# Products of the own stage in pairs with rings of six buffers, and another order of the first lead steps

## The diff under test

- The first eight fills of the lead stage take states 0 and 1 on channel groups 0 and 1, then both states on groups 2 and 3; before, it was state 0 on all four groups, then state 1. The transposes of groups 2 and 3 are issued one step later, and warm-up transposes stand before some of them. ScalarE waits for the sums of delta by group during the first 12 steps.
- The own products are made two at a time, in one instruction of 128x1024 (one of 128x512 in the two halves), nearly all by GpSimd; VectorE keeps one single product and the last pair. The rings hh and pp have six buffers instead of four, in place that the lead stage has left free.
- Five states instead of four are filled by a diagonal; all five diagonals are made before the first product, in buffers of their own.
- The gathers run up to six steps behind the fills, and half of the skip products (x times D_param) come ahead of the first gather.

```diff
-    WARM_UP, WARM_DELTA, WARM_FFN = 24, 28, 26
+    WARM_UP, WARM_FFN = 24, 26
...
-    BY_PE = [(n, a) for n in LEAD_DIAG for a in range(ND)]
+    BY_PE = [(n, a) for half in (0, 2) for n in (0, 1) for a in (half, half + 1)]
+    BY_PE += [(n, a) for n in LEAD_DIAG[2:] for a in range(ND)]
...
-    OWN_DIAG = [3, 6, 9, 12]
+    OWN_DIAG = [2, 5, 8, 10, 13]
...
-    PROD_BY_DVE = list(range(6, STEPS - SPLIT, 8)) + [SECOND - 3, SECOND - 1, RUNS - 1]
+    units = [(r, 2, 'pool') for r in range(0, STEPS - SPLIT, 2)]
+    for j, count, engine in [(0, 2, 'pool'), (2, 2, 'pool'), (4, 2, 'pool'), (6, 1, 'pool'), (7, 1, 'dve'),
+                             (8, 2, 'pool'), (10, 2, 'pool'), (12, 2, 'pool'), (14, 2, 'dve')]:
+        units.append((STEPS - SPLIT + j, count, engine))
...
-
-    BEHIND = 3
+    DSUM_KNOWN = 12
+
+    BEHIND = 6
+    RING = 6
+    GATHERED_BY = {SECOND: SECOND - 4, SECOND + 1: SECOND - 2, SECOND + 2: SECOND, SECOND + 3: SECOND, SECOND + 4: SECOND,
+                   SECOND + 5: SECOND + 2, SECOND + 6: SECOND + 2, SECOND + 7: SECOND + 4}
...
+        pe_lead_dut=3, warm_delta=28, warm_dut1=10, warm_dut2=0, warm_dut3=10,
...
-        dg = sb("dg", [P, 2, NT, P])
+        dg_more = sb("dg_more", [P, 2, NT, P])
+        dg = [delta[:, LEAD, j].rearrange("p (t q) -> p t q", t=NT) for j in range(ND)] + [dg_more[:, 0], dg_more[:, 1]]
...
+        more = ut[:, LEAD]
+        hh_pairs = [hh[:, 0:2], hh[:, 2:4], more[:, 0:2]]
+        pp_pairs = [pp[:, 0:2], pp[:, 2:4], more[:, 2:4]]
         st6 = sb("st6", [P, 2, NT, 6])
...
+        prod_of = []
+        for first, count, engine in units:
+            before = sum(1 for u in units if u[0] < first and u[2] == engine)
+            prod_of += [(prod_dve if engine == 'dve' else prod_pool, before + 1)] * count
+
+        def hh_of(r):
+            return hh_pairs[r % RING // 2][:, r % 2]
+
+        def pp_of(r):
+            return pp_pairs[r % RING // 2][:, r % 2]
+
+        def product_operands(first, count):
+            s, lo, hi = runs[first]
+            n = s // ND
+            per = NS // CG
+            at, wide = first % RING // 2, slice(first % 2, first % 2 + count)
+            rows = cb[:, n // per, n % per * CH + lo:n % per * CH + hi].unsqueeze(1).to_broadcast([P, count, hi - lo])
+            return pp_pairs[at][:, wide, lo:hi], hh_pairs[at][:, wide, lo:hi], rows
...
-                    if c == OWN and j >= 2:
-
-                        pool.wait_ge(fill_done, last_fill_of_diag[j - 2] + 1)
-                    nc.gpsimd.tensor_tensor(lead_dg[:, j] if c == LEAD else dg[:, j % 2], ident[:, :].unsqueeze(1).to_broadcast([P, NT, P]),
+                    if c == OWN:
+
+                        pool.wait_ge(dsum_ready, ND)
+                    nc.gpsimd.tensor_tensor(lead_dg[:, j] if c == LEAD else dg[j], ident[:, :].unsqueeze(1).to_broadcast([P, NT, P]),
                                             bt[:, c, :, n:n + 1].to_broadcast([P, NT, P]), ALU.mult).then_inc(dg_ready, 1)
...
-                def product(r):
-                    s, lo, hi = runs[r]
-                    n = s // ND
-                    per = NS // CG
-                    if r == min(q for q in PROD_BY_POOL if runs[q][0] // (ND * per) == n // per):
-                        pool.wait_ge(cb_in[n // per], 16)
-                    pool.wait_ge(step_done, STEPS + r + 1)
-                    if r >= 4:
-
-                        pool.wait_ge(gather_done, r - 3)
-                    nc.gpsimd.tensor_tensor(pp[:, r % 4, lo:hi], hh[:, r % 4, lo:hi],
-                                            cb[:, n // per, n % per * CH + lo:n % per * CH + hi], ALU.mult).then_inc(prod_pool, 1)
-
-                for r in range(RUNS):
-                    for j, n in enumerate(OWN_DIAG):
-                        if r == n * ND - 10:
-                            diagonal(OWN, j, n)
-                    if r in PROD_BY_POOL:
-                        product(r)
+                for j, n in enumerate(OWN_DIAG):
+                    diagonal(OWN, j, n)
+
+                def product(first, count):
+                    last = first + count - 1
+                    pool.wait_ge(cb_in[runs[first][0] // ND // (NS // CG)], 16)
+                    pool.wait_ge(step_done, STEPS + last + 1)
+                    if last >= RING:
+
+                        pool.wait_ge(gather_done, last - RING + 1)
+                    out, state, rows = product_operands(first, count)
+                    nc.gpsimd.tensor_tensor(out, state, rows, ALU.mult).then_inc(prod_pool, 1)
+
+                for first, count, engine in units:
+                    if engine == 'pool':
+                        product(first, count)
...
-                    if i < ND:
+                    if i < DSUM_KNOWN:
                         act.wait_ge(dsum_ready, a + 1)
-                    elif i == ND:
-                        act.wait_ge(dsum_ready, ND)
...
-                    nc.scalar.activation(ut[:, LEAD].rearrange("p a t -> p (a t)"), raw[k], ACT.Abs,
+                    nc.scalar.activation(dut[:, LEAD].rearrange("p t d -> p (t d)"), raw[k], ACT.Abs,
...
                 def lead_dut(a):
-                    pe.wait_ge(du_ready, a + 1)

                     pe.wait_ge(bt_ready, 1)
                     if a == 0:
@@ -926,6 +948,9 @@
                         pe.wait_ge(corr_ready, 2)
                     if a >= 2:
                         pe.wait_ge(dut_ready, a - 1)
+                    if a > 0:
+                        keep_warm(y[:, a % 2], AT[f"warm_dut{a}"])
+                    pe.wait_ge(du_ready, a + 1)
                     for t in range(NT):
                         i = nc.tensor.transpose(y[:, a % 2, t * P:(t + 1) * P], work[LEAD][:, a * CH + t * P:a * CH + (t + 1) * P], ident[:, :])
                     i.then_inc(dut_full, 1)
...
                     pe.wait_ge(dg_ready, c * len(LEAD_DIAG) + j + 1)
-                    if f < ND:
...
-                    t, a = divmod(q, ND)
+                    a, t = divmod(q, NT)
                     if q == 0:
                         pe.wait_ge(skip_dg_ready, 1)
+                        pe.wait_ge(dut_ready, ND + PAIRS)
                     i = nc.tensor.matmul(y[:, t, a * P:(a + 1) * P], ut[:, OWN, a, t * P:(t + 1) * P],
-                                         skip_dg[:, a], start=False, stop=False, skip_group_check=True)
+                                         skip_dg[:, a], start=(a == 0), stop=False, skip_group_check=True)
...
+                        i = nc.tensor.matmul(y[:, t, a * P:(a + 1) * P], pp_of(r)[:, t * P:(t + 1) * P],
+                                             ident[:, :], is_transpose=True, start=False,
...
+                keep_warm(y[:, 1], AT["warm_delta"])
                 lead_dut(0)
...
-                    if i == 2:
+                    if i == AT["pe_lead_dut"]:
                         lead_dut(2)
                         lead_dut(3)
...
+                gathered = [0]
+
+                def gather_behind(r):
+                    while gathered[0] < GATHERED_BY.get(r, r - BEHIND + 1):
+                        gather(gathered[0])
+                        gathered[0] += 1
+
                 for r in range(SECOND + EARLY + 2):
                     make_fill(r)
-                    if r >= BEHIND:
-                        gather(r - BEHIND)
-                    if SKIP_FROM <= r < SKIP_FROM + NT * ND:
-                        skip(r - SKIP_FROM)
+                    if r == 3:
+                        for q in range(SKIP_FIRST * NT):
+                            skip(q)
+                    gather_behind(r)
+                    if SKIP_FROM <= r < SKIP_FROM + (ND - SKIP_FIRST) * NT:
+                        skip(SKIP_FIRST * NT + r - SKIP_FROM)
...
-                gather(SECOND + EARLY + 2 - BEHIND)
                 make_fill(SECOND + EARLY + 2)
+                gather_behind(SECOND + EARLY + 2)
                 transpose_x(0)
-                r = SECOND + EARLY + 3
-                while r < RUNS:
-                    gather(r - BEHIND)
+                for r in range(SECOND + EARLY + 3, RUNS):
                     make_fill(r)
-                    r += 1
-                gather(RUNS - BEHIND)
+                    gather_behind(r)
                 z(0, 0)
-                for r in range(RUNS - BEHIND + 1, RUNS):
+                for r in range(SECOND + 4, RUNS):
                     gather(r)
                 z(0, 1)
...
-                def product(r):
-                    s, lo, hi = runs[r]
-                    n = s // ND
-                    per = NS // CG
-                    dve.wait_ge(cb_in[n // per], 16)
-                    dve.wait_ge(step_done, STEPS + r + 1)
-
-                    dve.wait_ge(gather_done, r - 3)
-                    nc.vector.tensor_tensor(pp[:, r % 4, lo:hi], hh[:, r % 4, lo:hi],
-                                            cb[:, n // per, n % per * CH + lo:n % per * CH + hi], ALU.mult).then_inc(prod_dve, 1)
```

(49 more changed lines are left out.)

## The program it belongs to

```python
def attn(x, W_xproj, W_dt, b_dt, A_log, D_param):     # x: (4, 1024, 512), layer-normalised
    x_dbl = einsum('bld,ed->ble', x, W_xproj)
    dlt, Bm, Cm = x_dbl[..., :64], x_dbl[..., 64:80], x_dbl[..., 80:]
    delta = softplus(einsum('blr,dr->bld', dlt, W_dt) + b_dt)
    A = -exp(A_log)                                    # 512 channels x 16 states
    # for every position: h = exp(delta * A) * h + delta * Bm * x ;  y = sum over states of h * Cm
    y = selective_scan(x, delta, A, Bm, Cm)
    return y + x * D_param

def ffn(x, w_fc, w_proj):                              # ternary weights, activations quantised to 8 bits
    return bitlinear(gelu(bitlinear(x, w_fc)), w_proj)

x = x + attn(layernorm(x), ...)
x = x + ffn(layernorm(x), w_fc, w_proj)
```

## Baseline

| what | value |
| --- | --- |
| time, median of 3 runs | 253.88 us (253.83 to 253.89) |
| time of the profiled execution | 253.99 us |
| its span on the slowest core | 252.2 us |
| PE busy | 227.1 us (90%) |
| DVE (VectorE) busy | 210.8 us (84%) |
| ACT (ScalarE) busy | 197.8 us (78%) |
| POOL (GpSimd) busy | 144.7 us (57%) |

### Its profile

How to read it: one execution, slowest core, us unless ns; L and a number is a source line. 1 busy time by engine, 2 the same in 40 slices (tenths; PEclk the granted TensorE clock), 3 DMA queues, 4 the chain that set the end, 5 groups by cost and what they waited for, 6 DMA issues and landing times.

```text
span 252.2 us, 4545 instructions; the slowest of 8 cores (249.4 to 252.2 us)
## 1 busy us (share of the span) xinstructions
PE 227.1 (90%) x1574; PEld 178.9 (71%) x1574; DVE 210.8 (84%) x360; ACT 197.8 (78%) x337; POOL 144.7 (57%) x159
## 2 busy tenths in 40 slices
PE   5879569999897996989999998988989999999995
PEld 5747468778886995879898786966854455555574
DVE  3569946699999999899999999999986499899431
ACT  2349996889996699999998989988549879875430
POOL 3013796895673653989989899888576300031010
PEclk9999968999999999799999999999999999999999
DMA  7998700002207347930000000000000000001101
GB/s 166 253 319 276 213 1 3 1 5 71 97 1 208 127 165 229 298 143 3 3 3 0 0 3 0 3 0 0 4 1 0 4 0 0 0 3 39 45 32 54
DMA packets 4672, 17.47 MB, mean 69 GB/s; under 512 B 1237, under 2 KB 1493, under 8 KB 2986
## 3 DMA queue, kind: packets, MB, share of 16 engines
q1 hardware_dynamic: 4650, 17.18, 22.1%
HBM read 16.09 MB, written 1.09 MB: 68 GB/s over the span
## 4 chain that ended last, share of the span: by engine, by line
PE 36%; POOL 17%; issue 4%; DVE 3%; POOLq 0%; DVEq 0%
POOL pp L543 16%; PE y L1073 11%; PE aux L1121 10%; PE y L986 5%; DVE hh L1342 2%; PE y L1104 2%; PE dbu L956 2%; PE dbu L1121 1%; PE aux L964 1%; PE dbu L301 1%; PE aux L956 1%; POOL dg L491 1%; PE dbu L1095 1%; PE dbu L1104 1%; PE dbu L964 1%
## 5 line engine op out<-in xcount | busy, mean ns | idle before, releaser
L543 POOL TENSOR_TENSOR pp<-hh,cb 128x512 f32<-128x512 f32 (+1 forms) x62 | 73.4, 1211 | 15.8 <-DVE hh L1342 13.8
L986 PE MATMUL y<-ident,pp 128*128 128x128 f32 x256 | 42.7, 286 | 6.7 <-POOL pp L543 3.7
L665 ACT ACTIVATE w<-delta,neg_a 128x512 f32<-128x512 f32 x64 | 44.2, 710 | 3.3 <-DVE hh L1342 3.3
L1342 DVE TENSOR_TENSOR_SCAN hh<-w,hst,aux 128x512 f32<-128x512 f32 (+1 forms) x40 | 42.9, 1101 | 2.2 <-ACT w L665 0.8
L986 PEld LDWEIGHTS y<-ident,pp 128*128 128x128 f32 x256 | 28.7, 143 | 15.6 <-POOL pp L543 11.2
L1342 DVE TENSOR_TENSOR_SCAN hh<-w,hst,dbu 128x512 f32<-128x512 f32 (+1 forms) x32 | 37.0, 1193 | 0.4 <-issue 0.3
L956 PE MATMUL dbu<-bs,dut 128*128 128x128 f32 x256 | 34.0, 286 | 1.7 <-DVE w L1316 1.2
L956 PEld LDWEIGHTS dbu<-bs,dut 128*128 128x128 f32 x256 | 32.2, 201 | 3.8 <-issue 3.3
L685 ACT ACTIVATE bs<-dut,bt 128x512 f32<-128x512 f32 x48 | 33.7, 709 | 0.0
L665 ACT ACTIVATE w<-dsum,neg_a 128x512 f32<-128x512 f32 x48 | 31.6, 710 | 0.9 <-DVE dsum L1228 0.9
L1073 PE MATMUL y<-w,delta 128*128 128x512 f16 x128 | 28.9, 379 | 0.4 <-DVE delta L1400 0.4
(11 more groups left out here) (177 smaller groups left out, 439.0 us busy)
## 6 DMA issues: line engine op xcount, KB each, us to landing
cb<-in_w_pieces SPq DMA_DIRECT2D x4, 1024.0 KB, 10.0
cb<-c_dram SPq DMA_DIRECT2D x4, 1024.0 KB, 5.6
xl<-in_x_lead SPq DMA_DIRECT2D x4, 256.0 KB, 4.0
xo<-in_x_own SPq DMA_DIRECT2D x2, 512.0 KB, 9.0
hh<-b_dram SPq DMA_DIRECT2D x1, 1024.0 KB, 6.8
work_lead<-in_w_pieces SPq DMA_DIRECT2D x1, 1024.0 KB, 7.1
dsum<-in_w_pieces SPq DMA_DIRECT2D x1, 1024.0 KB, 9.7
xl<-in_w_pieces SPq DMA_DIRECT2D x1, 1024.0 KB, 13.4
```

What stands on the lines that cost most here:

```text
L543: nc.gpsimd.tensor_tensor(pp[:, r % 4, lo:hi], hh[:, r % 4, lo:hi], cb[:, n // per, n % per * CH + lo:n % per * CH + hi], ALU.mult).then_i ...
L665: nc.scalar.activation(da[:, g % DA], source, ACT.Exp, scale=neg_a[:, a, n:n + 1]).then_inc(exp_ready, 1)
L986: i = nc.tensor.matmul(y[:, t, a * P:(a + 1) * P], pp[:, r % 4, t * P:(t + 1) * P], ident[:, :], is_transpose=True, start=(s == 0), stop=( ...
L1342: nc.vector.tensor_tensor_scan(hh[:, r % 4, lo:hi], da[:, (STEPS + s) % DA, lo:hi], fill[bank_of(fill_of_own[r])][:, lo:hi], hst[:, s:s + ...
```

## On the chip

New time over old: 0.966, so faster.

The changed kernel took 245.30 us (median of four runs, 244.93 to 245.34) beside 253.86 us of the kernel before (253.81 to 253.89): ratio 0.966, 95% interval 0.9643 to 0.9677, 8.6 us faster.

What follows compares the result with a forecast made beforehand. It took VectorE's waits for fills and TensorE's lowered clock to bind the early lead stage, and VectorE's scans, level with GpSimd's pairs, the own stage: 253.9 - 3 (lead) - 4.5 (own) = 246.4 us, range 243.4 to 250.2.

Steps and rivals of the forecast that it cites:

- Seven products leave VectorE: Own stage, first scan to first half scan: seven full products on VectorE, 4.8 us together, go to GpSimd.
- The own stage gains 4.5 us: Own stage: moving VectorE's products to GpSimd shortens the 72.9 us from first scan to first half scan; 4.5 us counted.
- 56 scans at 1.22 us: Own stage, VectorE: each scan takes half of a row of two, so 56 scans need about 68.6 us.
- second bound: Own stage, GpSimd: 28 pairs take 66.3 us, with 2.45 us for the first two scans 68.8 us, level with VectorE.
- GpSimd keeps pace with 28 pairs: Own stage: each pair costs GpSimd 2.37 us, its time for a 128x1024 product, so 28 pairs stay just level with VectorE.
- The case that was feared: Own stage: pairs cost 2 x 1.335 us, stretch 77.2 us; if the lead gives nothing, 258.2 us; chance of slower 0.08.
- The ring of six hides the jitter between VectorE and GpSimd: Own stage: six buffers absorb jitter while GpSimd's pairs run level with VectorE's scans; no separate size given.
- The lead stage gains 3 us: Start of lead stage: of VectorE's 5.2 us of waits for fills, 3 us are won; TensorE and direct products bind later steps.
- The new order takes the first fills off the late transposes: Lead stage: fills of steps 0 to 3 need no transposed input of groups 2 and 3; part of the 3 us.
- The warm-up transposes keep the clock up: Lead stage: extra transposes should hold TensorE's clock, at 6 and 8 tenths from 31.5 to 44 us; part of the 3 us.
- The end moves along unchanged: End of the own stage and feed-forward part: they shift earlier with no gain or loss of their own.

## Looking back

### Why the time came out a little below the forecast

**Cause.** The kernel got 8.6 us faster (253.86 to 245.30 us) mainly because VectorE's row of 56 full scans in the own stage became dense: from the first scan to the first half scan it took 65.63 us instead of 72.65 us, 7.0 us less. With the lead part of the change undone this stretch stayed at 65.6 us and the kernel took 248.08 us, so the own part alone gives about 5.7 us of time and the lead part 2.9 us more. The row became dense because seven products left VectorE (4.3 us) and because all its waits between the scans went (about 2.9 us on the slowest core).

**The forecast was 246.4 us, and the time lies 1.1 us below it.** The forecast took 3 us for the lead stage and 4.5 us for the own stage off 253.9 us. Both terms were off, in opposite ways: by the medians of the cores the lead stage gave 2.0 us and the own stage 7.0 us, and the end, which was to move along unchanged, took 0.7 us back. That the sum came so close is in part luck.

- *Seven products leave VectorE: right.* They held seven slots, 4.3 us in the old timeline. With three pairs put back on VectorE within the stretch it grew by 3.4 us, 1.12 us each, and the kernel took 249.18 us. These products did not run in VectorE's slack.
- *The own stage gains 4.5 us: too small, it was 7.0 us.* The step that failed is the length of the new stretch: 56 scans at 1.22 us, half of a row of two scans that reads 2.45 us. Such a row holds the tail of its last scan, which overlaps with the next one. From start to start a scan takes 1.172 us, so the stretch was sized 68.6 us and came to 65.6 us. The forecast also set GpSimd's 28 pairs, 68.8 us from the first scan, beside it as a second bound. They ended 68.2 us after the first scan, close to that, but 2.6 us after VectorE had begun the half scans, so they did not bound the stretch. Sized like this, the 72.9 us of before less 68.6 or 68.8 us give 4.3 or 4.1 us; the 4.5 us that was counted comes from neither. In other words the forecast left room for most of VectorE's old waits, 2.9 us on the core that was read, and all of them went.
- *What took the waits away was not in the forecast; it is narrowed down, not settled.* It is not the fifth diagonal state (with four states of diagonals: no waits, 65.63 us, 245.34 us) and not the pairs (with single products: 65.63 us too); and with three pairs put back on VectorE the stretch is longer by just their own time, which speaks against the leaving of the seven products. The timelines say where the waits were: on core 5 six scans waited, all between 102 and 134 us. Two of them, at 103.64 and 105.48 us, came in and right behind a stretch of 3.4 us from 101.7 us, in which TensorE's granted clock was at its lower level of 1.2 GHz. Seven of the eight cores had this dip; on the eighth (core 0), which held 2.4 GHz there, the stretch was 72.23 us, 0.6 us shorter than on core 5. No profiled execution with the new own stage had it. The other four, of 0.27 us each, lay where TensorE had a skip product to do behind each fill by a diagonal. Fill, gather and skip product then took 1.55 us a step, longer than a scan, and the scans followed at that distance:

```profile
114.72 1.06 PE L956 MATMUL aux<-dg,dut 128*128 128x128 f32 x8
115.61 0.60 PE L986 MATMUL y<-ident,pp 128*128 128x128 f32 x4
116.05 0.39 PE L973 MATMUL y<-skip_dg,ut 128*128 128x128 f32 x2
116.27 1.06 PE L956 MATMUL aux<-dg,dut 128*128 128x128 f32 x8
...
115.87 1.28 DVE L1342 TENSOR_TENSOR_SCAN hh<-w,hst,aux 128x512 f32<-128x512 f32 x1 [0.27 <-PE aux L956]
117.42 1.28 DVE L1342 TENSOR_TENSOR_SCAN hh<-w,hst,aux 128x512 f32<-128x512 f32 x1 [0.27 <-PE aux L956]
```

In the changed kernel no skip product falls on a diagonal state. But in the run with four diagonal states four of them do, at 1.55 us a step again, and no scan waits. There the first of these fills began 2.35 us ahead of its scan (106.92 and 109.27 us), in the kernel before 1.53 us (111.61 and 113.14 us). So what counts there is how far TensorE is ahead of the scans, and not the place of the skip products alone. Whether the rings of six, the gathers up to six steps behind, the diagonals made ahead of the first product or the first half of the skip products put it ahead was not taken apart; rings of six with the old products were not run either.

- *GpSimd keeps pace with 28 pairs: right.* A pair took 2.38 us beside the scans, where 2.37 us had been read from another 128x1024 product. One pair follows another after about 2.34 us, just as two scans do. The case that was feared, in which a pair takes as long as two single products of 1.335 us, did not come. Made one at a time, the products put GpSimd behind, and the kernel took 247.84 us, 2.5 us more, all of it among the half scans.
- *The ring of six hides the jitter between VectorE and GpSimd: right, and it was given no price.* With rings of four and all else as changed, the kernel took 251.97 us: VectorE waited for GpSimd before every second pair of scans, and the stretch grew by 5.65 us. These two engines run level, and without the room between them most of the gain of the own part is lost.
- *The lead stage gains 3 us: right for the core that was read, too much for the time; it was 2.0 us by the median of the cores.* On that core VectorE's waits of 5.2 us ahead of three early steps shrank to 0.8 us, and the stage went from 64.68 to 61.36 us, 3.3 us; part of what was freed was lost to later waits (from 40 to 45 us VectorE was busy 4.34 us before and 2.86 us after). The forecast had allowed for that, though it read VectorE as almost full from 44 us on, where the strip gives 6 tenths up to 50 us. But it was one of the two cores on which the clock had stayed at half for 6.8 us without a break. The other cores had taken 61.93 to 64.57 us, and now all take 61.4 us, so most of them gained less. The last core to finish in the profiled execution is now one that had held most of its clock before; its first lead step comes at 33.84 us, 1.2 us later than that of the slowest core before.
- *The new order takes the first fills off the late transposes: right. The warm-up transposes keep the clock up: right only together with the new order.* With the old order and the warm-up transposes the kernel took 248.02 us, no better than without both (248.08 us). TensorE's clock then still fell to its lower level of 1.2 GHz on four of eight cores (a mean of 0.66 of full from 35 to 40 us on one of them), and even on the cores that held 2.4 GHz the lead stage was 1.2 us longer than with the new order. There the third fill had to wait for the transposed input of group 2, and VectorE's third step waited 1.39 us for it. With the new order and without warm-up transposes the clock fell on six cores and the kernel took 245.96 us. With both it held on all eight. So the order is the larger part, and the transposes make it even over the cores, which counts because the slowest core sets the time. In the old kernel, TensorE on a core that fell to 0.50 had been busy only 2.0 of the 5 us before; in the changed one it was busy 4.1 us there. Busy time alone does not tell the cores apart, though: with the old order and the warm-up transposes TensorE was busy 3.0 to 3.2 of these 5 us on the four cores that held the clock and 3.0 to 3.3 us on the four that lost it.
- *The end moves along unchanged: almost.* The halves take 0.3 us longer, which was not traced further, and the feed-forward part 0.4 us. The latter can be read from the chain: between the first two feed-forward groups of TensorE now stand the gathers of four half products instead of two, eight transposes for four. Rows of the chain that ended last, before and after (start us, us, what):

```profile
184.95 1.89 PE y L1073 x8
186.84 0.44 PE y L986 x4
187.28 1.73 PE y L1073 x8
```

```profile
175.82 1.89 PE y L1108 x8
177.70 0.87 PE y L1012 x8
178.58 1.73 PE y L1108 x8
```

### What to carry to other kernels

Size a dense row of instructions by the distance of their starts over many of them, never by the duration of a short row, and ask of each wait in the old row whether the change also takes it away. Where two engines pass buffers at the same pace, the depth of the ring is part of the gain: here four buffers in place of six cost 6.7 us with the pairs in place, more than the 4.3 us that the seven products had held on VectorE. Before extra instructions are put in to hold a clock, first look whether the idle time itself can be filled with work that is ready earlier.

### What the runs showed of the hardware that was not expected

GpSimd was not slowed by VectorE's scans: its pairs took 2.35 to 2.40 us beside a row of scans without a gap, as long as the 2.37 us of another 128x1024 product in the kernel before. It was slowed by VectorE's products. In the kernel before, each of the seven products of GpSimd that ran beside one took 1.65 to 1.74 us, and the others 1.27 to 1.30 us. Two rows beside such a product, and a row of six:

```profile
118.62 0.67 DVE L1327 TENSOR_TENSOR pp<-hh,cb 128x512 f32<-128x512 f32 x1
118.78 1.65 POOL L543 TENSOR_TENSOR pp<-hh,cb 128x512 f32<-128x512 f32 x1 [0.50 <-DVE hh L1342]
...
120.61 7.49 POOL L543 TENSOR_TENSOR pp<-hh,cb 128x512 f32<-128x512 f32 x6 [0.17 <-issue]
```

The product reads two operands from SBUF, the scan one there (the decay, besides one column of start values) and the fill from PSUM. The Trainium skill, "SBUF — State Buffer", section "Who interferes with whom", says that a VectorE instruction with two SBUF inputs contends with a GpSimd instruction that reads SBUF, and one with at most one SBUF input, outside the two-port modes, does not. By that rule the trace agrees: 0.4 us more beside a product, nothing beside a scan. So each product that left VectorE also made one product of GpSimd shorter.
